# A two-layer graph attention on one core: later places in a body for node sums and edge logits, and another wait in front of the gathers

## What was changed

In front of a step GpSimd waits for the sums of the third last step instead of the fourth last, and the wait in front of the eighth gather is gone. ScalarE's `shares` moves behind `weigh_last`. On VectorE `node_shares` moves from the head of the body behind `scan_partitions`, `logits_of_edges` and `node_totals` move behind the three `weigh`, and `one_hots_of_edges` moves in front of `logits_of_edges`. TensorE hands over for the finished step instead of the weighed one, with `carries_back` and `next_rows` earlier among the four parts of the sums.

```diff
-                        pool.wait_ge(s["sum_done"], t.done(4))
+                        pool.wait_ge(s["sum_done"], t.done(3))
...
                         for j in range(SLOTS):
-                            if j == SLOTS // 2:
-
-                                pool.wait_ge(s["landed"][u], t.i * (16 * SLOTS) + 16 * (SLOTS // 2))
-                                nc.gpsimd.sem_inc(gathers_begun, 1)
                             nc.gpsimd.indirect_dma_start(
...
             def act_body(stored_, finished, weighed, landed, known_):
-                if finished:
-                    shares(finished)
                 if weighed:
                     exponentials(weighed)
...
                     weigh_last(weighed)
+                if finished:
+                    shares(finished)
...
             def dve_body(stored_, finished, weighed, landed, known_):
-                if finished:
-                    node_shares(finished)
+
                 if weighed:
                     falls(weighed)
                 if landed:
                     take_values(landed)
                     scan_runs(landed)
                     run_maxima(landed)
-                    logits_of_edges(landed)
-                if finished:
-                    node_totals(finished)
                 if weighed:
                     for nth in range(DVE_PARTS):
                         weigh(weighed, nth)
                 if landed:
                     scan_partitions(landed)
                 if finished:
+                    node_shares(finished)
+                if landed:
+                    one_hots_of_edges(landed)
+                    logits_of_edges(landed)
+                if finished:
+                    node_totals(finished)
                     node_means(finished)
...
-                if landed:
-                    one_hots_of_edges(landed)
                 if finished:
                     residual(finished)
...
                     ends_to_rows(landed)
+                if finished:
+                    hand_over(finished)
                 if weighed:
-                    hand_over(weighed)
                     sum_up(weighed, 0)
-                    sum_up(weighed, 1)
                 if stored_:
                     next_rows(stored_)
                 if weighed:
-                    sum_up(weighed, 2)
+                    sum_up(weighed, 1)
                 if landed:
                     carries_back(landed)
                 if weighed:
+                    sum_up(weighed, 2)
                     sum_up(weighed, 3)
```

## What the kernel has to compute

```python
h = jnp.maximum(_layernorm(x), 0.0)
for W, a_s, a_d, b in layers:                       # two layers, self loops added
    g = (h @ W).reshape(n, 4, 64)
    alpha_s = jnp.sum(g * a_s, axis=-1)
    alpha_d = jnp.sum(g * a_d, axis=-1)
    e = leaky_relu(alpha_s[src] + alpha_d[dst], 0.2)
    ex = jnp.exp(e - segment_max(e, dst)[dst])
    alpha = ex / segment_sum(ex, dst)[dst]
    h = gelu(segment_sum(g[src] * alpha[:, :, None], dst).reshape(n, 256) + b)
out = x + h
```

## The kernel as it stood

| what | value |
|---|---|
| time, median of 3 runs | 4756.17 us (4755.18 to 4757.59) |
| profiled execution: its own time, its span | 4754.39 us, 4752.6 us |
| GpSimd (POOL) busy | 3045.3 us, 64% of the span |
| VectorE (DVE) busy | 3548.4 us, 75% |
| TensorE (PE) busy | 2772.0 us, 58% |
| ScalarE (ACT) busy | 2243.6 us, 47% |
| granted TensorE clock, mean share of full | 0.758 |

### One profiled run, no edit

How to read it: one execution, slowest core, us unless ns; L and a number is a source line. 1 busy time by engine, 2 the same in 40 slices (tenths; PEclk the granted TensorE clock), 3 DMA queues, 4 the chain that set the end, 5 groups by cost and what they waited for, 6 DMA issues and landing times.

```text
span 4752.6 us, 55671 instructions
## 1 busy us (share of the span) xinstructions
PE 2772.0 (58%) x9786; PEld 1909.0 (40%) x9786; DVE 3548.4 (75%) x12391; ACT 2243.6 (47%) x7167; POOL 3045.3 (64%) x3188
## 2 busy tenths in 40 slices
PE   6566666666666666666644555555555555555555
PEld 5344444444444444444433333333333333333333
DVE  5577777777777777777756777777777777777777
ACT  4344444444444444444434444444444444444444
POOL 3366666666666666666636666666666666666664
PEclk9777777777777777777767777777777777777777
DMA  7444444444444444444434544445454545444543
GB/s 216 137 133 133 131 134 133 135 135 134 134 134 134 134 134 134 134 134 134 134 89 129 139 139 136 138 139 140 138 140 140 141 140 140 140 139 138 139 136 94
DMA packets 325448, 645.46 MB, mean 136 GB/s; under 512 B 97250, under 2 KB 194954, under 8 KB 325306
## 3 DMA queue, kind: packets, MB, share of 16 engines
q0 software_dynamic: 151008, 429.04, 33.2%
q1 hardware_dynamic: 128520, 171.76, 12.0%
q10 hardware_dynamic: 45890, 44.36, 2.7%
HBM read 597.18 MB, written 47.71 MB: 136 GB/s over the span
## 4 chain that ended last, share of the span: by engine, by line
POOL 53%; issue 24%; DMA 14%; PE 5%; DVE 2%; ACT 0%; POOLq 0%; SPq 0%; DVEq 0%; ACTq 0%
POOL rows_all L494 53%; DMA rows_all<-table,edge 13%; PE bank L1090 3%; PE bank L1040 1%; DMA table<-row 1%; PE bank L1098 0%; DVE stats L742 0%; DMA xg<-in_x_dram 0%; DVE of_node L927 0%; DVE hnT L764 0%; PE bank L1028 0%; DVE node_logit L925 0%; PE bank L1112 0%; POOLq L487 0%; DVE heir L954 0%
## 5 line engine op out<-in xcount | busy, mean ns | idle before, releaser
L494 POOL DMA_INDIRECT rows_all<-table,edge x3136 | 3005.5, 958 | 1655.2 <-issue 1054.0
L1090 PE MATMUL bank<-rows_all,onehot 128*128 128x264 f32 x6272 | 1929.0, 468 | 5.5 <-DVE rows_all L851 4.7
L1090 PEld LDWEIGHTS bank<-rows_all,onehot 128*128 128x128 f32 x6272 | 1431.6, 235 | 466.5 <-DVE rows_all L851 168.4
L1077 PE MATMUL bank<-ident,ahead 128*4 128x128 f32 x224 | 82.8, 370 | 1468.3 <-DVE behind L864 1468.3
L565 ACT ACTIVATE rows_all<-rows_all 128x64 f32<-128x64 f32 x3584 | 877.9, 337 | 3.7
L851 DVE TENSOR_TENSOR rows_all<-rows_all,bank 128x768 f32<-128x768 f32 (+1 forms) x672 | 659.0, 1038 | 0.0
L1077 PEld LDWEIGHTS bank<-ident,ahead 128*4 128x4 f32 x224 | 18.4, 82 | 1546.0 <-DVE behind L864 1546.0
L856 DVE COPY value<-rows_all 128x56 f32<-128x56 f32 x224 | 53.9, 241 | 767.3 <-DMA rows_all<-table,edge 767.3
L1098 PE MATMUL bank<-total,heir 128*128 128x264 f32 x448 | 278.9, 726 | 420.8 <-DVE heir L954 420.8
L603 ACT ACTIVATE row<-bank 128x264 f32<-128x264 f32 x112 | 43.7, 390 | 918.9 <-PE bank L1112 918.9
L871 DVE TENSOR_TENSOR onehot<-bank,dloc 128x1792 f32<-128x1792 f32 x224 | 453.5, 2025 | 7.7
(11 more groups left out here) (170 smaller groups left out, 3656.3 us busy)
## 6 DMA issues: line engine op xcount, KB each, us to landing
dst_b<-dst_row SPq DMA_DIRECT2D x224, 448.0 KB, 3.9
rows_all<-table,edge POOLq DMA_INDIRECT x3136
self_row<-table SPq DMA_DIRECT2D x224, 132.0 KB, 2.4
table<-row ACTq DMA_DIRECT2D x113, 132.0 KB
x_row<-in_x_dram SPq DMA_DIRECT2D x112, 128.0 KB, 2.1
out_dram<-y_out ACTq DMA_DIRECT2D x112, 128.0 KB
table<-row ACTq DMA_DIRECT2D x24, 528.0 KB, 3.8
xg<-in_x_dram SPq DMA_DIRECT2D x24, 512.0 KB, 3.6
```

Of the source, the lines that this page charges most:

```text
L494: nc.gpsimd.indirect_dma_start(out=G[u][:, j, :], out_offset=None, in_=table[L][0:N, :], in_offset=bass.IndirectOffsetOnAxis(ap=index[:, j ...
L1090: last = nc.tensor.matmul(bank[3 + t.half][:, 0:ROW], onehot[t.half][:, j, :], G[t.u][:, j, :], start=(j == 0), stop=(j == SLOTS - 1))
```

## Measured

Change in run time: -10.9%.

The changed kernel took 4236.9 us (median of 8 runs, 4234.45 to 4238.45) against 4756.45 us before (8 runs): a ratio of 0.8908, 95% interval 0.8898 to 0.8917. That is 519.6 us less, 2.32 us for each of the 224 steps.

What follows compares the result with a forecast made beforehand. GpSimd's gathers were taken to bound both layers; removing the stop saves 2.33 us in each of 224 steps, 4756 - 522 = 4234 us, plus about 20 us for lagging engines: 4255 us, range 4205 to 4430.

Steps and rivals of the forecast that it cites:

- its stop in front of the eighth gather: GpSimd, each step: waiting for its first seven gathers costs 2.63 us; removal saves 2.33 us, over 224 steps 522 us.
- 1.2 us of spare time: VectorE, layer 2: body takes about 16.4 us of a 17.6 us step, so 1.2 us stay free.
- GpSimd's new wait passed: In front of a step: sums ended 12.6 us after values before, gather would begin about 15.5 us after landing; rarely holds.
- The term that was mis-sized: GpSimd's gathers: each holds it 0.958 us, the next follows after 0.30 us, so fourteen need about 17.6 us.
- 20 us for steps in which VectorE or TensorE lags: Whole kernel: about 20 us added to 4234 us for lagging steps, giving 4255 us.
- the sum without the 20 us: Whole kernel: 4756 less 522 us for the stops gives 4234 us, before the allowance for lagging engines.
- slack for TensorE: New orders: edge logits and node sums, asked for later, leave TensorE more slack; no size given.
- The way to a slower kernel: Gathers without the stop: half at 1.33 us make a step 20.2 us, about 4800 us; chance of slower overall 0.05.

## Review

### Why the prediction was right, and where it missed

**The stop was the cost.** The prediction said that GpSimd's issue of gathers bounds both layers, that its stop in front of the eighth gather costs 2.63 us less an ordinary gap of 0.30 us, and that 224 stops make 522 us. The kernel became 519.6 us shorter (4756.45 to 4236.9 us). The main cause is the stop, shown from both sides: with the stop alone taken out of the old kernel it took 4288.9 us against 4753.5 us, 464.6 us less; with the stop put back into the changed kernel it took 4773.9 us, and nothing of the gain was left. GpSimd's waits for its own gathers, 596.7 us in 224 places before, are absent after; the gaps at those places add up to 68 us there. The line of the kernel before:

```profile
POOL rows_all L494 <- DMA rows_all<-table,edge: 596.7, 224, 5.1
```

The stop is dear because a gather needs time to land. In the trace of the changed kernel VectorE, which waits for them, begins to take a step's values 1.8 to 2.5 us after GpSimd finished the last gather of that step in layer 2, and 2.6 to 3.8 us after in layer 1. During a stop GpSimd does nothing for such a time, 596.7 / 224 = 2.66 us in the mean, once a step. The Trainium skill, "DMA: Bandwidth & Descriptors", section "Anatomy of one DMA — SWDGE (gpsimd) path", gives a fixed cost of about 2.0 us for a DMA of this kind, most of it spent until the write is confirmed. The trace agrees in layer 2 (1.8 to 2.5 us); in layer 1 the landing took longer (2.6 to 3.8 us), and why stays open.

**The other engines could follow.** The prediction gave VectorE 1.2 us of spare time in a step of 17.6 us; in layer 2 a step took 17.7 us and VectorE waited 1.48 us of it. It expected the sums earlier and GpSimd's new wait passed: in one body of layer 2 they end 10.5 us after the values are taken (12.6 us before), and the gather that asks for them begins at 15.8 us (15.5 forecast). With the wait for the fourth last step put back in the changed kernel, the time is 4239.2 us: the same.

**The term that was mis-sized.** The sum took a gather as 0.958 us whatever VectorE does beside it, took 522 us off for the stops, and added 20 us for steps in which VectorE or TensorE lags. No such lag shows: no wait of GpSimd for sums exceeds 0.3 us. The idle time ahead of the gathers fell by 532.0 us, 10 us more than the 522, in part because the stops of both layers were 2.66 us in the mean and not the 2.63 us of layer 2. And the gathers grew to 0.963 us, 14.9 us in all, for which the sum had no term. The two misses nearly cancel, so it is partly luck that 4234 us, the sum without the 20 us, is within 3 us of the measured 4236.9 us. The missing term can be much larger: with the stop out and the old orders of the bodies, gathers take 0.978 us, 62.6 us more than before, and the kernel takes 4288.9 us. The new orders are worth 49.7 us (4288.9 to 4239.2 us, both with the wait for the fourth last step), and 43.8 us of that are shorter gathers (3068.1 against 3024.3 us). The prediction had named the orders only as slack for TensorE and gave them no time.

**How an order of VectorE lengthens a gather.** SBUF and PSUM are two memories on the chip; the gather takes its indices from SBUF. A gather that begins while VectorE runs certain instructions is held until they end. With the stop out and the old orders, VectorE ran `carry`, `weight` and the add of `summed` without a break, each with both operands in SBUF, and 176 gathers began between 0.3 us before and 0.1 us after the start of that add (counted from 440 us on). All of them took over 1.0 us, 1.31 us in the mean instead of 0.95 us, and whenever they began they ended 0.82 us after the add did. With the same add at the same place, but one operand in PSUM, 11 of 182 took over 1.0 us (0.963 us in the mean), and the kernel fell from 4288.9 to 4265.7 us. In the changed kernel 45 gathers begin in the same stretch around the add, but nearly all beside `heir`, which has one operand from a full tile, and take 0.975 us in the mean. So what VectorE is running when the gather begins decides, not the add as such.

The 23 us are what was left of more. The held gathers at the add had cost 176 x 0.36 = 63 us; with the operand in PSUM the next gather of a step came earlier and met other instructions of VectorE, and part of that came back. That the rest of the 49.7 us comes from VectorE in the same way was not tried, but the trace with the stop out alone bears it out: all 344 gathers over 1.0 us ended 0.82 us after the end of a VectorE instruction, to within 0.02 us, and only 17% of the 2588 shorter ones did.

The Trainium skill, "SBUF — State Buffer", section "Who interferes with whom", says that a VectorE instruction with two SBUF inputs contends with a GpSimd instruction that reads SBUF, through a read interface that they share, and that the one that comes second is blocked. The trace agrees where VectorE came first: moving one operand of the add out of SBUF brought its gathers from 1.31 to 0.963 us. Where a gather came first it differs: the add behind those 45 gathers of the changed kernel took its usual 0.42 us.

**The way to a slower kernel** that the prediction named, gathers that crowd each other to 1.33 us, did not come: the mean gather is 0.963 us. The 1.33 us gather in the trace of before began 0.15 us after VectorE's `onehotT` instruction, which ran for 0.67 us, and ended 0.8 us after it:

```profile
2918.61 0.67 DVE L829 TENSOR_SCALAR onehotT<-dst_b,node 128x1792 bf16<-128x1792 int16 x1
```

By these times it was held by a neighbour on VectorE and not by another gather. That instruction has one operand from a full tile, so two operands in SBUF are not the only thing that holds a gather.

### What to carry to other kernels

Where one queue issues without a break, a stop for its own transfers costs their whole latency less an ordinary gap each time; if the buffers are already guarded by a wait that is passed early, the stop can go. Its price in idle time can be read from the waits: 596.7 us less 224 gaps of 0.30 us is 530 us, and the idle time fell by 532 us. The gain can be less, if more gathers become long: 519.6 us with the new orders, 464.6 us with the old ones. When GpSimd's gathers are the bound, the engine beside it counts even where it has spare time: look for gathers that are longer than the rest, see which VectorE instruction lies on their starts and ends a fixed time before they do (0.82 us here), and move it, or one of its operands to PSUM. An order of work that helps in one rhythm can harm in another (49.7 us gained here without the stop, 20 us lost with it, there together with the new wait), so it is worth measuring after the rhythm has changed, not before.

### What was not expected of the hardware

A gather's length depends on what VectorE has begun when the gather starts: 0.95 us as a rule, 1.31 us in the mean around an add from SBUF at the end of a row of such instructions, and 0.963 us around the same add with an operand in PSUM. With the stop out alone, 20 gathers that began 0.07 to 0.09 us ahead of that row took 0.95 us. Since VectorE's body starts with a landing and the gathers follow each other every 1.25 us, the same instruction meets the same gather in most steps: the collision of 0.36 us with the add came 176 times in some 209 steps instead of averaging out.
